# Moving the read-back, residual and norms of the last four batches from the Kronecker stage into the state stage

### What is the reference?

```python
x = x + _L0_ffn_ref(_layernorm(x), ...)     # Kronecker stage
x = x + _L1_attn_ref(_layernorm(x), ...)    # state stage

def _L0_ffn_ref(x, ...):                    # rows of 1024 = 4 tokens
    h = kmoe(x.reshape(-1, 1024), W_up, A_up, B_up, ..., TOP_K=2)
    h = gelu(h)
    return kmoe(h, W_down, A_down, B_down, ..., TOP_K=2).reshape(x.shape)

def _L1_attn_ref(x, A, B_w, B_b, C_w, C_b, D_w, D_b, s_w1, s_b1, s_w2, s_b2, g_w, g_b):
    s = sigmoid(silu(x @ s_w1.T + s_b1) @ s_w2.T + s_b2)
    u = (x @ B_w.T + B_b) * s
    # h_t = h_{t-1} @ A.T + u_t over the 112 tokens of a batch
    y = hs @ C_w.T + C_b + x @ D_w.T + D_b
    return y * sigmoid(x @ g_w.T + g_b)
```

### What does the change do?

In the Kronecker stage SyncE still waits until the last quarter's stores have landed, but no longer reads that quarter back, and VectorE no longer adds or measures the last four batches. The state stage's SyncE issues this read-back first, ahead of the next stage's weights. Its VectorE normalises chunk 0, works out the norms of batches 4 to 11, waits for the read-back, adds it to batches 12 to 15, takes their statistics and prepares their norms separately (`norm3`), all ahead of `gated(0)`. GpSimd's power is split in the same way, and VectorE waits for both powers after `gated(0)`.

```diff
-        x_rows, y_rows = core.scratch("x_rows", [R, 4 * D]), core.scratch("y_rows", [R, 4 * D])
+        x_rows, core.y_rows = core.scratch("x_rows", [R, 4 * D]), core.scratch("y_rows", [R, 4 * D])
+        y_rows = core.y_rows
...
             def give_back(q, s):
                 c = 2 * q + s
                 sp.wait_ge(stored[q], (s + 1) * 4 * DMA)
+                if c == NCH - 1:
+                    return
...
             def residual(q):
-                for c in range(NCH // CHUNKS * q, NCH // CHUNKS * (q + 1)):
+                for c in range(NCH // CHUNKS * q, min(NCH // CHUNKS * (q + 1), NCH - 1)):
...
+        rest, norm3 = core.semaphore("rest"), core.semaphore("norm3")
+        ve_e = Progress(core, "vector_rest", "out", "stats")
...
         @block.sync
         def _(sp):
+            by_batch = core.y_rows.rearrange("n (q c) -> (n q) c", q=4).rearrange("(b t) c -> t b c", t=T)
+            sp.dma_start(core.y[0:T, NB - U:NB, :], by_batch[:, NB - U:NB, :]).then_inc(rest, DMA)
             run.prefetch(sp)
...
         @block.gpsimd
         def _(pool):
-            norm_pool(core, norm)
+            norm_pool(core, norm, U, NB - U)
+            norm_pool(core, norm3, NB - U, NB)
             norm_pool(core, lead, 0, U)
...
             normalise(0)
-            norm_vector(core, dve, norm)
+            norm_vector(core, dve, norm, U, NB - U)
             dve.wait_ge(run.arrived, run.loads)
             nc.vector.tensor_tensor(ydb[:, :], self.cb, self.db, ALU.add).then_inc(summed, 1)
+            dve.wait_ge(rest, DMA)
+            for u in range(U):
+                x = core.x[0:T, NB - U + u, :]
+                nc.vector.tensor_tensor(x, x, core.y[0:T, NB - U + u, :], ALU.add).then_inc(ve_e.step("out", u), 1)
+            for u in range(U):
+                dve.wait_ge(ve_e.sem, ve_e.at(0, "out", u))
+                row_stats(core, dve, NB - U + u).then_inc(ve_e.step("stats", u), 1)
+            dve.wait_ge(ve_e.sem, ve_e.at(0, "stats", U - 1))
+            norm_vector(core, dve, norm3, NB - U, NB)
             gated(0)
             normed_rest(core, dve, norm)
+            normed_rest(core, dve, norm3)
```

### What did one profiled run look like?

The page is one execution under the profiler, slowest core; times in us unless marked ns, Lnnn a source line. Parts: engine busy times, 40 slices in busy tenths (PEclk is TensorE's granted clock), DMA queues, the critical chain, the costliest instruction groups (busy, mean ns, idle before and its releaser), DMA issues. The chain is left out here.

```text
span 3549.8 us, 74996 instructions
## 1 busy us (share of the span) xinstructions
PE 3156.9 (89%) x30324; PEld 2185.9 (62%) x30324; DVE 1803.9 (51%) x4527; ACT 1186.3 (33%) x2326; POOL 929.1 (26%) x773
## 2 busy tenths in 40 slices
PE   8986999999986886879778999779998999989989
PEld 3333555555666783657544555569997886566656
DVE  7887454452233363443486666543333762355543
ACT  1222333333213333221234565422222562244433
POOL 1000442442000000324517787611111210104001
PEclk9998999999989997989999999879999999999989
DMA  4222100000233010443701110078886300021100
GB/s 150 59 63 84 33 9 17 9 9 0 51 55 25 4 30 25 130 127 127 216 2 50 28 33 27 8 259 327 332 331 239 118 12 13 22 74 51 53 15 19
DMA packets 173983, 287.23 MB, mean 81 GB/s; under 512 B 79184, under 2 KB 144261, under 8 KB 164338
## 3 DMA queue, kind: packets, MB, share of 16 engines
q1 hardware_dynamic: 166194, 262.48, 23.9%
q0 software_dynamic: 7488, 20.46, 1.8%
HBM read 244.49 MB, written 28.48 MB: 77 GB/s over the span
## 5 line engine op out<-in xcount | busy, mean ns | idle before, releaser
L2646 PE MATMUL ps<-L_ffn_xsT,arena 128*128 128x128 f32 x2584 | 304.0, 277 | 1.2 <-DVE L_ffn_xsT L2445 1.0
L2646 PEld LDWEIGHTS ps<-L_ffn_xsT,arena 128*128 128x128 f32 x2584 | 296.4, 193 | 4.0 <-DVE L_ffn_xsT L2445 3.5
L162 POOL TENSOR_TENSOR rstd<-nsc,mhalf 112x4 f32<-112x4 f32 (+2 forms) x24 | 39.2, 1635 | 907.1 <-DVE nsc L155 906.1
L821 POOL TENSOR_TENSOR L_xattn_rn<-L_xattn_ss,mhalf 125x16 f32<-125x16 f32 (+1 forms) x64 | 185.7, 2901 | 257.2 <-DVE L_xattn_ss L884 257.2
L3327 POOL TENSOR_TENSOR L_xattn_pT<-L_xattn_pT,L_xattn_keep 125x678 int32<-125x678 int32 x128 | 190.2, 1507 | 75.4 <-ACT L_xattn_pT L3582 75.4
L2544 ACT ACTIVATE L_ffn_silu<-ps,arena 128x128 f32<-128x128 f32 x280 | 102.8, 367 | 268.9 <-PE ps L2646 253.6
L702 PE MATMUL ps<-L_attn_prod,arena 128*32 128x448 f32 (+28 forms) x672 | 159.0, 506 | 28.4 <-DVE L_attn_prod L511 28.1
L2454 DVE SCALAR_TENSOR_TENSOR L_ffn_hT<-ps,arena,L_ffn_silu 128x128 f32<-128x128 f32 x280 | 98.0, 351 | 155.3 <-ACT L_ffn_silu L2544 155.2
L998 PE MATMUL ps<-arena,L_xattn_cT 128*125 128x512 f32 x384 | 166.1, 592 | 0.0
L2323 POOL DMA_INDIRECT L_ffn_rows_out<-L_ffn_ys,L_ffn_dest x78 | 79.6, 1020 | 319.4 <-DVE L_ffn_ys L2463 303.7
L2659 PE MATMUL ps<-arena,L_ffn_hT 128*128 128x256 f32 x646 | 152.9, 381 | 6.9 <-ACT L_ffn_ys L2553 6.9
(11 more groups left out here) (602 smaller groups left out, 6823.1 us busy)
## 6 DMA issues: line engine op xcount, KB each, us to landing
arena<-in_L_ffn_up SPq DMA_DIRECT2D x35, 2056.0 KB, 8.0
arena<-in_L_ffn_down SPq DMA_DIRECT2D x35, 1152.0 KB, 8.6
L_xattn_ctxT<-in_ctxT SPq DMA_DIRECT2D x48, 375.0 KB, 3.7
arena<-in_L_ffn_up SPq DMA_DIRECT2D x43, 384.0 KB, 5.0
L_attn_a<-L_attn_skew SPq DMA_DIRECT2D x16, 784.0 KB, 5.1
L_xattn_ctx<-in_ctx SPq DMA_DIRECT2D x30, 375.0 KB
arena<-L_xattn_kp SPq DMA_DIRECT2D x64, 93.8 KB, 3.3
L_xattn_mask<-in_mask SPq DMA_DIRECT2D x32, 164.1 KB, 8.3
```

Of the source, the lines that this page charges most:

```text
L821: nc.gpsimd.tensor_tensor(rn[0:r, i], ss[0:r, i], core.mhalf[0:r, 0:H], ALU.pow).then_inc(po_r.step("root", i), 1)
L2646: ins = nc.tensor.matmul(ps[:, 2 + b % 4, half * TS:(half + 1) * TS], self.up(i % WU, k, half * HM + m), xsT[:, i % 2, k], start=(k == 0), ...
```

### What were the times without the change?

| | |
|---|---|
| time, median of 3 (lowest to highest) | 3550.14 us (3547.33 to 3570.36) |
| profiled execution: its own time, its span | 3551.58 us, 3549.8 us |
| mean granted TensorE clock, share of full speed | 0.946 |
| TensorE matmul (PE) busy | 3156.9 us, 89% of the span |
| VectorE (DVE) busy | 1803.9 us, 51% |
| ScalarE (ACT) busy | 1186.3 us, 33% |
| GpSimd (POOL) busy | 929.1 us, 26% |

### What happened to the run time?

Run time stayed within half a per cent, down by 0.23%.

| | before | after |
|---|---|---|
| time, median of 20 (lowest to highest) | 3549.91 us (3543.95 to 3570.36) | 3543.0 us (3531.58 to 3556.2) |
| profiled execution: its own time, its span | 3551.58 us, 3549.8 us | 3536.07 us, 3534.2 us |
| mean granted TensorE clock in it | 0.946 | 0.949 |
| VectorE busy, operations | 1803.9 us, 4527 | 1804.4 us, 4534 |
| GpSimd busy, operations | 929.1 us, 773 | 929.4 us, 774 |

The ratio of the times is 0.9977, 95% interval 0.9968 to 0.9986. The kernel became faster by 0.23%, between 0.14 and 0.32%, that is by 5 to 11 us. The ratio is not the quotient of the two medians: those lie 6.9 us apart, which would be 0.9981.

What follows compares the result with a forecast made beforehand. The prediction took nothing at the seam to be bound by TensorE, with VectorE idle awaiting the read-back, and TensorE to set the pace in most later stages. Sum: 3550.1 - 6.3 = 3543.8 us, range 3538 to 3550.

Steps and rivals of the forecast that it cites:

- the new stage start 6.35 us earlier: At the seam, the old block ends near 1338.6 and `normalise(0)` starts near 1339.0, 6.35 us earlier than 1345.35.
- The read-back would take 3.7 us: In the state stage, the read-back is issued near 1339.0 and lands at 1342.7; VectorE is done near 1346.5.
- the gate at 10.2 us: First gate of the state stage, claimed at 1339.0 + 10.2 = 1349.2, later than VectorE's and GpSimd's work.
- the forecast's own sum leaves 2.7: VectorE ahead of the first gate: done near 1346.5, gate at 1349.2, 2.7 us of slack.
- GpSimd's power would end 9.8 us after the start: State stage, ahead of the gate: GpSimd's power takes at most 2.27 us and ends near 1348.8.
- The strongest way to a slower kernel: Read-back shares transfer engines with the next stage's weights; at 15 us instead of 3.7, the time would be 3552 us.
- Nothing behind the gate would give the gain back: After the first gate the stage shifts as a whole; TensorE sets the pace in most later stages.
- The 6.3 us: Gain at the seam of the two stages, subtracted from 3550.1 us to give 3543.8 us, 0.18%.

### Why was the prediction right?

The prediction was that the time would fall from 3550.1 to 3543.8 us, because a transfer, four adds and four statistics leave the seam of two stages, where every engine waits for them, and go into a stretch in which VectorE is idle. Measured were 3543.0 us and a ratio of 0.9977 (0.9968 to 0.9986). The main cause is as forecast: the state stage's first operation came 6.99 us after the issue of the last stores instead of 13.30, and the work that moved was hidden behind the first chunk's way through TensorE and ScalarE, so that the stage after it began 112.34 us after those stores instead of 117.83.

- *The old block would end when the stores have landed, and the new stage start 6.35 us earlier.* It was 6.31 us. When the same work was moved into the new stage but put ahead of its first operation, that operation came after 13.52 us and the time was that of before (3551.76 us; the kernel before, timed beside it, 3552.37; ratio 1.0005, 0.9989 to 1.0021). The early end of the block alone is worth nothing. What counts is that the first chunk is sent off before the wait.
- *The read-back would take 3.7 us and VectorE be done 7.5 us after the stage's start, ahead of the gate at 10.2 us.* It took 4.00 us; VectorE's last norm operation ended 7.6 us after the start (1341.06 against 1333.48), and the gate came at 10.84. In a kernel that left out the read-back, the adds and the statistics the gate came at 10.90 us, no earlier. With 10.54 us of further work of VectorE put ahead of the gate it came 7.08 us later, so about 3.5 us of slack were left (the forecast's own sum leaves 2.7).
- *GpSimd's power would end 9.8 us after the start.* It ended at 8.7 us, since the power for four batches took 1.01 us where the price of twelve, 2.27 us, had been used as a bound.
- *The gate would keep its 10.2 us from the start.* It came 0.66 us later. Four matmuls ahead of it took 2.16 us instead of 1.67, and the four before them 3.35 instead of 3.16, at a granted clock of 0.63 in this stretch against 0.67. So the next stage began 5.49 us earlier in this pair of executions, not 6.3. The forecast held these matmuls at the price of the one trace of before, with no term for the clock; its range of 3538 to 3550 us was wide enough to cover that. One execution can differ from another by more than 0.66 us here: a kernel that is the same up to these four matmuls, with extra work of VectorE behind, took 2.95 us for them. But in the trace of the kernel with the change, and in those of all four kernels altered from it, the clock rose later than in the trace of before. Whether the change itself makes it rise later stays open, as there is one trace of the kernel before.
- *The strongest way to a slower kernel was a read-back delayed by the weights issued behind it.* That did not happen: 4.00 us, where the four read-backs of the kernel before landed 3.6 to 4.1 us after their issue.
- *Nothing behind the gate would give the gain back.* From the gate to the next stage the two kernels took 94.35 and 94.51 us, and the four kernels altered from the changed one 94.0 to 94.8. The 20 executions give a gain of 5 to 11 us, which holds both the 5.49 us of the traces and the 6.3 of the forecast. That the median fell within 1 us of the forecast is in part luck: executions of one kernel lie up to 25 us apart.
- *The 6.3 us were summed from the transfer's flight and VectorE's adds and statistics.* How they split (3.8 and 2.5 us at the start of the stage) was read from the trace of a kernel that waited for the landing in the old block and did only the adds and statistics later. Its time (ratio 0.998, 0.9964 to 0.9996) is too coarse to confirm the split.

The Trainium skill has the rule at work, on its page "DMA: Bandwidth & Descriptors", section "Rules for kernel authors": issue a transfer early, compute, and wait for its semaphore late. The traces agree. The read-back was issued no earlier than before, 6.93 us after the last stores against 6.56; what moved is the wait, with the work that hangs on it, behind the first chunk's start.

### What carries over to other kernels?

At the seam of two stages that end in a barrier, ask of every wait, add and statistic at the end of the first what the first chunk of the second needs of it; what only later chunks need can follow the first chunk's start. Look for the engine's idle time in that chunk, add up what is to go in, and check that it ends before the next thing that waits for that engine. And read a gain of a few microseconds as a distance between two rows on either side of the change: the spans of two single profiles differed by 15.6 us, of which 5.5 lay where the change acts.

### What did the runs show of the hardware that was not expected?

- The time of one and the same kernel spreads by more than this change is worth, and it goes with TensorE's mean clock. In 20 executions of the kernel with the change the time ran from 3531.58 us, at a mean granted clock of 0.948, to 3556.2 us at 0.942; over all 20 the correlation of time and clock is -0.82. That the clock is the whole cause is not shown: ahead of the last stores the two profiled executions lay 5.56 us apart with TensorE busy for the same time at the same clock.
- In the stretch from the state stage's start to the first gate the mean granted clock read 0.67 in the kernel before, 0.63 with the change, 0.60 with the read-back put back into the old block and 0.58 with the moved work put ahead of the first chunk, after TensorE had been idle for 10.3 to 16.8 us. In each of these traces the clock stood at the lower of its two levels (1.2 and 2.4 GHz) when the stretch began and rose once within it: 6.8 us after the stage's first operation in the kernel before, then 8.1, 9.2 and 9.9 us. The same four matmuls took 1.67, 2.16, 2.69 and 3.05 us there (the last is L1925 in the trace with the moved work put ahead). The rise in the kernel before and in the one with the change (PEclk is the mean granted clock of a row, as a share of the upper level):

```profile
core 0: us, PE busy (x) PEld busy (x) DVE busy (x) ACT busy (x) POOL busy (x), PEclk, DMA share, GB/s
1345.35:1352.00 6.65, 4.84 (x12) 2.84 (x13) 2.22 (x12) 3.53 (x4) 2.27 (x1) 0.50 0.36 118
1352.00:1353.00 1.00, 1.00 (x3) 0.45 (x3) 0.00 (x0) 0.47 (x1) 0.00 (x0) 0.92 0.00 0
```

```profile
core 0: us, PE busy (x) PEld busy (x) DVE busy (x) ACT busy (x) POOL busy (x), PEclk, DMA share, GB/s
1333.48:1341.00 7.52, 5.70 (x13) 3.25 (x14) 5.66 (x27) 3.68 (x5) 1.64 (x1) 0.50 0.60 166
1341.00:1342.00 1.00, 1.00 (x3) 0.46 (x2) 0.06 (x1) 0.98 (x2) 0.86 (x1) 0.71 0.00 0
```

The Trainium skill says on the page "TensorE: Matmul & The Clock Gate", section "What's actually happening", that the clock gate knows only these two levels; the granted clock records of these traces hold only 0.5 and 1, which agrees.
